# Statistics of untouched columns taken during the small network's last layer, and a quarter of tile 2's second-layer weights loaded into XT

**Profiler page.** How to read it: one execution, slowest core, us unless ns; L and a number is a source line. 1 busy time by engine, 2 the same in 40 slices (tenths; PEclk the granted TensorE clock), 3 DMA queues, 4 the chain that set the end, 5 groups by cost and what they waited for, 6 DMA issues and landing times.

```text
span 568.3 us, 9997 instructions
## 1 busy us (share of the span) xinstructions
PE 527.9 (93%) x3229; PEld 286.3 (50%) x3229; DVE 184.7 (32%) x556; ACT 144.5 (25%) x508; POOL 72.6 (13%) x99
## 2 busy tenths in 40 slices
PE   5889999998999999999999899999999999788884
PEld 3546668454466475445455444445555365334432
DVE  5998998746100201366720111110011101100110
ACT  3467665022011011004202222112222122202211
POOL 4000000090000000000013122112221112112011
PEclk9999999999999999999999899999999999999998
DMA  6149941003020010227899999999999999999980
GB/s 129 15 155 431 427 171 38 1 1 94 0 75 0 1 73 0 76 66 270 306 398 418 412 424 421 422 424 422 426 423 419 419 427 413 416 421 429 422 361 18
DMA packets 26514, 145.85 MB, mean 257 GB/s; under 512 B 10479, under 2 KB 12729, under 8 KB 16882
## 3 DMA queue, kind: packets, MB, share of 16 engines
q1 hardware_dynamic: 23282, 142.92, 62.3%
q0 software_dynamic: 3200, 2.50, 2.1%
HBM read 142.38 MB, written 4.72 MB: 259 GB/s over the span
## 4 chain that ended last, share of the span: by engine, by line
PE 71%; DMA 16%; DVE 6%; issue 3%; ACT 1%; POOL 1%; DVEq 0%; ACTq 0%; SPq 0%; POOLq 0%
PE P L1194 14%; PE P L1108 14%; DMA w<-in_L_ffn_W 13%; PE P L981 9%; PE P L991 7%; PE P L811 6%; PE P L1000 4%; DMA XT<-normed_rows,C 3%; PE P L1159 2%; DVE stats L1334 2%; PE P L812 1%; DVE H L1309 1%; PE P L1172 1%; PE P L837 1%; PE P L894 1%
## 5 line engine op out<-in xcount | busy, mean ns | idle before, releaser
L1194 PE MATMUL P<-w,FB 128*64 128x256 f32 x1024 | 117.0, 385 | 5.0 <-DMA w<-in_L_ffn_W 5.0
L1108 PE MATMUL P<-w,H 128*64 128x512 f32 x448 | 100.2, 595 | 8.8 <-DMA w<-in_L_ffn_W 8.3
L1194 PEld LDWEIGHTS P<-w,FB 128*64 128x64 f32 x1024 | 72.6, 138 | 43.9 <-issue 10.6
L1597 DVE COPY H<-P 128x512 f32<-128x512 f32 x30 | 20.7, 691 | 198.8 <-PE P L1108 198.4
L737 ACT ACTIVATE FB<-P,FB 128x64 f32<-128x64 f32 x256 | 54.4, 360 | 117.4 <-PE P L1159 117.4
L1108 PEld LDWEIGHTS P<-w,H 128*64 128x64 f32 x448 | 32.1, 137 | 68.5 <-issue 57.9
L811 PE MATMUL P<-H 125*126 125x500 bf16 x176 | 56.7, 399 | 4.1 <-DVE H L1309 1.7
L1309 DVE TENSOR_SCALAR H<-iota,small 125x626 bf16<-125x626 f16 x176 | 55.9, 380 | 4.6 <-PE P L812 1.6
L981 PE MATMUL P<-G,XT 128*125 128x512 f32 x120 | 52.0, 592 | 0.0
L636 ACT ACTIVATE H<-G,small 125x126 bf16<-125x126 f16 x132 | 43.9, 391 | 26.6 <-PE P L812 23.7
L991 PE MATMUL P<-C,H 125*128 125x313 f32 (+1 forms) x160 | 42.4, 425 | 0.0
(11 more groups left out here) (313 smaller groups left out, 435.5 us busy)
## 6 DMA issues: line engine op xcount, KB each, us to landing
w<-in_L_ffn_W SPq DMA_DIRECT2D x53, 2048.0 KB, 26.1
w<-in_L_ffn_W SPq DMA_DIRECT2D x14, 1024.0 KB, 9.6
G<-in_L_gnn_W SPq DMA_DIRECT2D x3, 1024.0 KB, 5.6
G<-in_L_ffn_W SPq DMA_DIRECT2D x2, 1024.0 KB, 8.2
C<-in_L_ffn_W SPq DMA_DIRECT2D x2, 1024.0 KB, 10.3
xs<-in_L_ffn_W SPq DMA_DIRECT2D x2, 1024.0 KB, 11.1
xn<-in_L_ffn_W SPq DMA_DIRECT2D x2, 1024.0 KB, 10.7
xs<-in_x SPq DMA_DIRECT2D x1, 1120.0 KB
```

The costliest lines, as they stand in the source:

```text
L1108: mm = nc.tensor.matmul(P[g * SA:(g + 1) * SA, h, :], xT[b][:, k, :], w1a[k][:, h, g], start=(k == 0), stop=(k == KD - 1))
L1194: mm = nc.tensor.matmul(P[g * SA:(g + 1) * SA, 7, 0:256], hT[:, m, :], w2_sb[b][:, m, g * 256:(g + 1) * 256], start=False, stop=(m == MH - 1))
```

**Starting point.**

| what | value |
|---|---|
| PE, PEld, DVE, ACT, POOL busy | 527.9, 286.3, 184.7, 144.5, 72.6 us |
| chain that ended last, by engine | PE 71%, DMA 16%, DVE 6%, issue 3% |
| PE waits for expert weights, L1108 and L1194 | 8.3 and 5.0 us |
| PE waits for gathered rows, L1053 | 3.4 us in two waits |
| landing of the six 2 MB W2 loads of L442 issued from 303.9 to 343.7 us | 11.1, 13.3, 18.6 us (min, median, max) |

**Task.**

```python
def _layernorm(x, axis=-1, eps=1e-05):
    m = jnp.mean(x, axis=axis, keepdims=True)
    v = jnp.var(x, axis=axis, keepdims=True)
    return (x - m) / jnp.sqrt(v + eps)

x = x + gnn0(_layernorm(x))      # 20,000 edges, 512 -> 128 -> 512
x = x + ffn0(_layernorm(x))      # see below
x = x + gnn1(_layernorm(x))      # three layers 512 -> 512 with relu
x = x + fff1(_layernorm(x))      # 16 experts, one per row

# ffn0: a three-layer network of 160 features gives a digit pair and a carry;
# its output is its input, changed in columns 128 to 160 only:
out = x
out = out.at[..., 128:144].add(2.0 * oh_lo)
out = out.at[..., 144:160].add(2.0 * oh_hi)
out = out.at[..., 160].add(carry)

# fff1: a router (15 logits, a tree of depth 4) picks an expert e for each row
h = gelu(xf @ W1[e] + b1[e])     # 512 -> 2048, W1[e] is 4 MB
y = h @ W2[e] + b2[e]            # 2048 -> 512, W2[e] is 4 MB
```

**Patch.** The statistics of columns 162 to 511 of the five chunks are taken earlier, while VectorE waits for the small network; behind the network's result only columns 0 to 161 are read, and `bn_aggr` joins the two sets. ScalarE takes over the bias copy of the network's first half of rows, and one warming matmul of seven goes. SyncE issues W2's first quarter of tile 2 into XT columns 0 to 2047 once the logits are computed, and not after tile 0's use of the buffer; for that `x_row`, `x_rowB` and `y_sb` move to the last chunks of `xn` and `xs`, `y_sbB` to H, and `sel` to another part of XT. The new places bring waits for the stores of `xs` and `xn`, and the clearing of `x_rowB` moves behind tile 0's row copy.

```diff
+        stats2 = H[:, 2000:2000 + NCH * 12].rearrange("p (c s v) -> p c s v", c=NCH, s=2)
...
-        y_sb = [XT[:, 1024 + b * 256:1280 + b * 256] for b in range(2)]
-        y_sbB = XT[:, 384:512]
-        sel = XT[:, 1792:1792 + NCH * SA].rearrange("p (c s) -> p c s", c=NCH)
-        x_row = XT[:, 0:256]
-        x_rowB = XT[0:2 * SB_, 512:768]
+        y_sb = [xs[:, NCH - 1, b * 256:(b + 1) * 256] for b in range(2)]
+        y_sbB = H[:, 2176:2304]
+        sel = XT[:, 2048:2048 + NCH * SA].rearrange("p (c s) -> p c s", c=NCH)
+        x_row = xn[:, NCH - 1, 0:256]
+        x_rowB = xn[0:2 * SB_, NCH - 1, 256:512]
+
+        w2_two = XT[:, 0:HID].rearrange("p (m n) -> p m n", m=4)
...
             first_of_two(2)
+            sp.wait_ge(s_lgT, 2)
+            sp.dma_start(w2_two, W2[2, 0:HID // 2, :].rearrange("(p m) n -> p m n", p=128)[:, 0:4, :]).then_inc(s_w2_two, 16)
             sp.wait_ge(s_xst, 16 * 2 * NCH)
...
-            for q in range(4):
+            for q in range(1, 4):
...
-            act.wait_ge(s_y3, 2)
-            nc.scalar.activation(y3T[:, HALF:N_NODES], P[:, 5, 0:N_NODES - HALF], ACT.Identity, bias=b3_c[:, 0:1]).then_inc(s_y3c, 1)
+            for h, (a, b) in enumerate(HALVES):
+                act.wait_ge(s_y3, h + 1)
+                nc.scalar.activation(y3T[:, a:b], P[:, 4 + h, 0:b - a], ACT.Identity, bias=b3_c[:, 0:1]).then_inc(s_y3c, 1)
...
+            act.wait_ge(s_ost, 16 * 2 * NCH)
             act.wait_ge(s_b1T, 1)
...
-            keep_warm(7, C[0:NC, 0, 0:DIM])
+            keep_warm(6, C[0:NC, 0, 0:DIM])
...
                 def second_a(q):
-                    if q % 2 == 0:
-                        if b or first:
+                    apart = isinstance(p, int) and i == 2
+                    if apart and q == 0:
+                        pe.wait_ge(s_w2_two, 16)
+                    elif q % 2 == 0 or (apart and q == 1):
+                        if b or first or q < 2:
                             pe.wait_ge(s_w2[b][q // 2], 16 * (p + 1))
                         else:
-                            pe.wait_ge(s_w2[0][q // 2], 16 * (p + 2))
+                            pe.wait_ge(s_w2[0][1], 16 * (p + 2))
...
-                        last = nc.vector.bn_stats(stats[0:NC, c, :], xs[0:NC, c, :])
+                        last = nc.vector.bn_stats(stats2[0:NC, c, 0, :] if halves else stats[0:NC, c, :], xs[0:NC, c, 0:CHANGED if halves else DIM])
...
-                        last = nc.vector.bn_aggr(mv[0:NC, c, :], stats[0:NC, c, :])
+                        last = nc.vector.bn_aggr(mv[0:NC, c, :], stats2[0:NC, c].rearrange("p s v -> p (s v)") if halves else stats[0:NC, c, :])
...
-            dve.wait_ge(s_y3, 1)
-            ts(y3T[:, 0:HALF], P[:, 4, 0:HALF], b3_c[:, 0:1], None, ALU.add).then_inc(s_y3c, 1)
+            dve.wait_ge(s_xsum, 1)
+            for c in range(NCH):
+                nc.vector.bn_stats(stats2[0:NC, c, 1, :], xs[0:NC, c, CHANGED:DIM])
             dve.wait_ge(s_y3, 3)
...
-            dve.wait_ge(s_xsum, 1)
             tt(xs[0:NC, :, 128:160], xs[0:NC, :, 128:160], oh[0:NC].rearrange("p (c s) n -> p c (s n)", s=2), ALU.add)
             link(tt(xs[0:NC, :, 160:161], xs[0:NC, :, 160:161], car[0:NC, :].unsqueeze(2), ALU.add))
-            norm()
+            norm(halves=True)
...
-            nc.vector.memset(x_rowB, 0.0).then_inc(s_rowB, 1)
...
+            dve.wait_ge(s_xst, 16 * 2 * NCH)
             dve.wait_ge(s_xrow, 1)
             nc.vector.tensor_copy(x_row, P[:, 0, 0:256]).then_inc(s_xrowc, 1)
+            nc.vector.memset(x_rowB, 0.0).then_inc(s_rowB, 1)
```

More of the change, by code:

```diff
@@ L56 @@
 FCOLS = 108
+CHANGED = 162
 NE, HID = 16, 2048
@@ L235, in build @@
         s_w1 = [[sem(f"w1_in{b}_{j}") for j in range(2)] for b in range(2)]
+        s_w2_two = sem("w2_in_tile2_quarter")
         s_w1_two, s_w2_end, s_w1q = sem("w1_in_tiles2_5"), sem("w2_in_end"), sem("tile0_w1_block_used")
@@ L1193, in second_a @@
                         for g in range(2):
-                            mm = nc.tensor.matmul(P[g * SA:(g + 1) * SA, 7, 0:256], hT[:, m, :], w2_sb[b][:, m, g * 256:(g + 1) * 256],
+                            w2 = w2_two[:, m] if apart and q == 0 else w2_sb[b][:, m]
+                            mm = nc.tensor.matmul(P[g * SA:(g + 1) * SA, 7, 0:256], hT[:, m, :], w2[:, g * 256:(g + 1) * 256],
                                                   start=False, stop=(m == MH - 1))
@@ L1325, in _, with norm @@
             batch_no = [0]
-            def norm(chunk_ready=None, batches=ALL_CHUNKS, ahead=0):
+            def norm(chunk_ready=None, batches=ALL_CHUNKS, ahead=0, halves=False):
                 for first, end in batches:
```

**Effect.** Run time went down by 0.63%.

The kernel takes 565.72 us (median of 4 runs, 565.47 to 568.05) against 569.98 us before (median of 4, 569.43 to 571.41). The ratio is 0.9937 with a 95% interval of 0.9909 to 0.9964. The profiled execution of after is the longest of its four (568.05 us, span 565.2); the other three spans lie near 563.8 us, so its trace is read for stretches and not for the total.

A forecast was written before the change was run, and what follows sets the result against it. The prediction took the network-to-layernorm chain, with VectorE's statistics on it, and the expert stage's transfers as bounds. It summed 570.4 - 1.8 (statistics) - 2.1 (early megabyte) = 566.5 us, 8 times in 10 between 565.0 and 568.6.

The forecast's parts named there:

- The statistics: Layernorm ahead of the graph layers: five statistics shrink from 3.08 to about 1.3 us, so 1.8 us leave the path.
- the long statistics fit into VectorE's idle time: Before the network's result: 350 other columns need some 2.2 us and should just fit VectorE's 2.64 us idle before 132.25.
- The end of the expert stage is set by transfers: Expert stage: PE is full, yet transfers set the end; chain waits some 35 us on weights, DMA full from about 282.
- The size of the quarter's gain: Megabyte issued near 263 instead of 293: costs 2.5 us at 420 GB/s, 2.1 us of it won in idle DMA time.
- The later queue seems deep enough not to run dry: Expert stage's later DMA queue: stays filled though 2 us shorter, as 2 MB loads need at least 11.1 us to land.
- The feared loss: Early megabyte competes with row stores and tile 1's gather, PE and buffer release slip, long statistics overrun: about 572 us.

**Why the prediction was right.**

**The outcome and its cause.** The kernel went from 569.98 to 565.72 us; 566.5 us was predicted, in a range of 565.0 to 568.6. The main cause is two separate savings that both reach the end. Behind the small network the layernorm's statistics stand on the chain that sets the time, and the five of them shrank from 3.08 to 1.25 us; with this part alone the kernel took 568.77 us beside 570.17 us. And the expert stage ends when its transfers end, so a megabyte moved from its full queue into transfer time that was idle shortens it: with the whole change but this load issued late the kernel took 567.47 us, with the early issue 565.50 us in the same comparison, 2.0 us less.

**The statistics: right.** It was said that 1.8 us leave the chain and that the long statistics fit into VectorE's idle time. From the network's result to the first graph matmul it took 9.88 us before and 8.12 after, 1.76 us less; the statistics of the 350 other columns took 2.22 us and left VectorE 1.82 us idle. The timed gain of this part alone, 1.4 us by medians and 1.6 by the ratio of 0.9972 (0.9960 to 0.9984), agrees.

**The end of the expert stage is set by transfers: right.** TensorE is full for long stretches there, which invites the opposite reading. When the quarter was loaded a second time, late and used by nobody, the kernel took 567.49 us and not 565.50: an unused megabyte costs some 2 us (2.8 if each kernel is set against the one before beside it) though TensorE's work did not change. The early megabyte is free to within about 1 us: with both loads the ratio to the kernel before was 0.9970, with the statistics alone and the load at its old place 0.9972. A faster TensorE does not help there, either. In the trace of before its granted clock fell to 0.70 and 0.50 in the two stretches from 318 to 322 us; in the trace with the statistics alone it stayed at 1.00. So the 2 MB load that was issued at 324.26 us was issued at 320.67, 3.6 us earlier, yet the span was only 1.2 us shorter.

**The size of the quarter's gain: right in sum, by two misses that cancel.** The quarter was to save 2.1 us, and the timed difference is 2.0. It was put at a cost of 2.5 us in the full queue, of which 2.1 would be won, as the idle time ahead of tile 0 was thought not wholly open to it. It was wholly open: in 12 us from the first load ahead of tile 0 the engines moved at 364 GB/s where it had been 276, or 1.06 MB more, all of the quarter. That was one miss; the next paragraph has the other, which works against it. That the sum came out is partly luck.

**"The later queue seems deep enough not to run dry": this step failed.** It was read from the shortest landing, 11.1 us, of the next 2 MB loads. That says how much was queued with the quarter at its old place, and the change takes away just one of the loads that made it so. In the 8 us around the next W2 load the rate fell from 432 to 377 GB/s, with one microsecond at a DMA share of 0.72 and 254 GB/s. With the quarter loaded at both places it was 425 GB/s. The dip is worth 0.44 MB, about 1.0 us at 420 GB/s. Over 56 us from the first load ahead of tile 0 this trace made up for part of it and moved 0.90 MB more than before (384 against 368 GB/s), or 2.1 us. Two other traces with the quarter early lost more. In the slowest execution of the repeated whole change it was 373 GB/s and with the quarter alone 372, only 0.3 and 0.2 MB more than before, so some 0.8 MB of the early megabyte, 1.9 us at 420 GB/s, was lost again. With the quarter loaded at both places it was 384 GB/s.

**The feared loss did not come.** The early load was to slow the row gather ahead of tile 1, and TensorE with it, in the worst case. That gather took 5.98 us where it took 6.80 (6.70 in the trace of the repetition). The wait for a later tile's rows, near 317 us, did grow, from 2.10 to 2.28 us, and to 2.54 and 3.04 in the two traces that lost most. Moving rows and outputs out of XT was neutral: with the new places alone the kernel took 569.40 us beside 569.38.

**What stays open.** The parts do not add up. In one comparison the statistics alone gave 1.4 us, the quarter alone 1.1 us (ratio 0.9980, 0.9961 to 0.9998) and both together 4.7. The whole change with the quarter late is 2.7 us under the kernel before, the statistics alone 1.4 us, though they differ only in the places of rows and outputs, which by themselves change nothing; their intervals just touch. Some of this lies in single executions. From the first load ahead of tile 0 to the end of the span it took 306.3 us before, 304.2 in the trace of the changed kernel, but 306.0 in the trace of its repetition and 305.6 with the quarter alone. The last two were executions above their kernel's median (569.77 against 565.50, 570.41 against 569.12). So the gain from the early quarter seems to differ from execution to execution, with how far the queue runs down behind it. This is not shown, as each kernel has a trace of one execution only.

**What to carry to other kernels.**

When the last stage is bound by its transfers, look for idle time of the DMA engines ahead of it, and move bytes there into any memory that is dead by then; loading the same bytes twice is a cheap test of whether early ones are free and late ones cost. Then look at the place that the load left: a landing time of several us is queue that the load itself helped to make, and without it the next loads can find the queue nearly empty. On a chain of one engine, a reduction over data of which most is final can be split by columns, and the columns that leave are saved at the engine's rate, here 0.366 us for 350 columns on VectorE.

**What the runs showed that was not expected.**

TensorE's clock can fall in the warming matmuls behind the network, and then they set the pace. Warming matmuls have no use for their result; they keep TensorE busy while it waits for the next rows. In the profiled run of the repeated whole change the granted clock was 0.81 and 0.89 in two stretches where it was 1.00 before, so part of the time it was at the lower level of 1.2 GHz and not at 2.4, though TensorE had been busy for 10.0 of the 10 us from 120 to 130 us. The busy columns are PE, PEld, DVE, ACT, POOL, then the clock:

```profile
130.00:135.00 5.00, 4.36 (x29) 2.21 (x22) 2.93 (x13) 0.87 (x2) 0.00 (x0) 0.81 0.18 19
135.00:142.00 7.00, 7.00 (x31) 4.18 (x30) 5.00 (x20) 1.81 (x5) 0.00 (x0) 0.89 0.47 176
```

The warming matmuls and the transposes behind them in that trace:

```profile
132.84 7.09 PE L782 MATMUL P<-C,ident 125*128 125x512 f32 x12
139.77 2.30 PE L847 MATMUL P<-ident,xn 125*128 125x125 f32 x20
```

The six warming matmuls (12 passes in the trace) took 7.09 us, where they took 5.40 in the first trace of the changed kernel, and the transposes began at 139.77 us, 1.7 us after VectorE had begun to write the rows that they need (138.07). In that first trace, with the shorter chain, there is only 0.43 us between the last warming matmul's end and the transposes, where before it was 1.35 us, so such a fall now reaches the chain. That execution took 569.77 us, the longest of its six.

The weight stream held 417 to 427 GB/s in 13 of the 14 slices of the page between 339 and 537 us. The Trainium skill, "DMA: Bandwidth & Descriptors", section Bandwidth, gives 435 GB/s as the ceiling on the SBUF side, and 425 GB/s as measured for a 16 MB load by a single core whose neighbour is idle; with both cores of the pair streaming it gives about 358 GB/s for each. This kernel runs on one core, and its trace agrees with the single-core figure, for loads of 1 and 2 MB in a full queue.
